# The last LayerNorm, gate products and placement moved into the mixer's loop

### Which function is being tuned?

```python
def _L1_attn_ref(x, W_in, b_in, W_out, b_out, decay, mix):
    shifted = jnp.pad(x, ((0, 0), (1, 0), (0, 0)))[:, :-1]
    inp = mix * x + (1.0 - mix) * shifted
    h = jax.nn.relu(jnp.einsum('bsd,ed->bse', inp, W_in) + b_in)
    # scan over the sequence: state = state * decay + h_t
    return jnp.einsum('bsd,ed->bse', states, W_out) + b_out

def _L1_ffn_ref(x, Wg, bg, W1, b1, W2, b2):
    xf = x.reshape(-1, Hd)
    logits = xf @ Wg + bg
    idx = jnp.argmax(softmax(logits), axis=-1)
    h = gelu(jnp.einsum('th,ehi->tei', xf, W1) + b1)
    y = jnp.einsum('tei,eih->teh', h, W2) + b2
    return the y of expert idx

...
x = x + _L1_attn_ref(_layernorm(x), ...)
x = x + 0.5 * _L1_ffn_ref(_layernorm(x), ...)
```

### What was edited?

The stage r = 3 of the four route functions is gone. Its work on chunk c is spread over the mixer's loop, which runs 13 iterations in place of 10: statistics and normalisation in iteration c + 3, turning, gate products and choice in iteration c + 4, counting and slots of a group of two chunks in the iteration behind. GpSimd issues the scatters of groups 0 and 1 between its residual additions, those of groups 2 and 3 behind them. The mixer's PSUM banks shrink from eight to six (turning alternates between two, not four), so that the gate work has one bank for turning, one for products and one each for turned logits and counts. The scaled shifted input (`OLD`) has one buffer in place of two; ScalarE makes it ahead of the ReLU and VectorE mixes ahead of the scan. VectorE makes the tables at the mixer's end.

```diff
 def pe_mixer(k):
-    for n in range(NC + 2):
+    at = R3 * NT // 2
+    for n in range(NC + BEHIND + 1):
...
-                if pair >= 4:
-                    nc.tensor.wait_ge(s.mix_xt, pair - 3)
+                if pair >= 2:
+                    nc.tensor.wait_ge(s.mix_xt, pair - 1)
...
+        if r3_group_of(n - 1) is not None:
+            pe_count(k, R3, r3_group_of(n - 1))
+        cr = r3_chunk(n)
+        for m in range(KD):
+            if cr is not None:
+                pe_r3_turn(k, 2 * cr + m)
+            c = n - 1
...
                 ins.then_inc(s.mix_h, 1)
+            if cr is not None:
+                pe_r3_logits(k, 2 * cr + m)
         c = n - 2
...
+            if half == 0 and cr is not None:
+                for m in range(KD):
+                    pe_r3_back(k, 2 * cr + m)
+
+def pe_r3_turn(k, p):
+    nc.tensor.wait_ge(s.xn, R3 * NT + 2 * p + 2)
+    if p % 2:
+        nc.tensor.wait_ge(s.xtr, at + p)
+    else:
+        nc.tensor.wait_ge(s.mix_tmp, min(2 * (p // 2 + BEHIND - 2), 2 * NC))
...
+    for i in range(2):
+        for c in range(KD):
+            ins = nc.tensor.transpose(k.bank[5][...], k.XN[:, 2 * p + i, c * P:(c + 1) * P], k.IDENT[:, :])
+
+def pe_r3_logits(k, p):
+    nc.tensor.wait_ge(s.xtr, at + p + 1)
+    if p:
+        nc.tensor.wait_ge(s.lt, at + p)
...
+    for c in range(KD):
+        ins = nc.tensor.matmul(k.bank[6][0:E, 0:2 * P], k.WG[1][:, c, :], t.XTR[...], ...)

 def act_mixer(k):
-    for n in range(NC + 1):
+    for n in range(NC + BEHIND + 1):
         # chunk n: normalise, evict the turned tokens, as before
+        if cr is not None:
+            act_r3_turned(k, 2 * cr)
         # OLD of chunk n (was behind the ReLU)
+        ahead = r3_chunk(n, BEHIND - 1)
+        if ahead is not None:
+            nc.scalar.wait_ge(s.r3_stat, ahead + 1)
+            nc.scalar.activation(k.SD[...], k.MV[...], ACT.Sqrt, ...).then_inc(s.r3_std, 1)
+        for m in range(KD):
+            if m and cr is not None:
+                act_r3_turned(k, 2 * cr + 1)
             # ReLU of chunk n - 1, half m
+            if cr is not None:
...
+                nc.scalar.activation(t.LT[:, p % 2, :], k.bank[6][0:E, 0:2 * P], ACT.Copy).then_inc(s.lt, 1)
+        if ahead is not None:
+            nc.scalar.wait_ge(s.r3_scale, ahead + 1)
+            for tile in range(4 * ahead, 4 * ahead + 4):
+                act_normalise(k, tile, k.XN[:, tile, 0:D]).then_inc(s.xn, 1)

 def dve_mixer(k):
-    for n in range(NC + 2):
+    for n in range(NC + BEHIND + 1):
+        ahead = r3_chunk(n, BEHIND - 1)
+        if ahead is not None:
+            dve_r3_statistics(k, ahead)
+        if r3_group_of(n - 1) is not None:
+            dve_rows(k, R3, r3_group_of(n - 1))
         # the mixer's own additions and statistics, as before
         # INP of chunk n (was behind the scan)
+        if ahead is not None:
+            nc.vector.wait_ge(s.r3_std, ahead + 1)
+            # reciprocal and shift of chunk ahead
         # scan of chunk n - 1, bias of chunk n - 2
+        if r3_group_of(n) is not None:
+            dve_choose(k, R3, r3_group_of(n))
+    dve_tables(k)
+
+def dve_r3_statistics(k, c):
+    nc.vector.wait_ge(s.mix_x, 2 * c + 2)
+    # bn_stats and bn_aggr of tiles 4c to 4c + 3

 def pool_mixer(k):
...
+        if o in (2 * BEHIND, 2 * BEHIND + 4):
+            pool_send(k, R3, (o - 2 * BEHIND) // 4, k.slots1)
         nc.gpsimd.wait_ge(s.mix_tmp, o + 1)
         # residual addition o
+    for g in range(2, NG):
+        pool_send(k, R3, g, k.slots1)
```

More of the change, by code:

```diff
@@ L114 @@
     "qb_in0 qb_in1 sign_d sign_a acc sum nf n2 ctx "
-    "mix_in scal mix_xn mix_turned mix_xt mix_zero mix_edge mix_old mix_inp mix_h mix_ht mix_state mix_o mix_tmp mix_x"
+    "mix_in scal mix_xn mix_turned mix_xt mix_zero mix_edge mix_old mix_inp mix_h mix_ht mix_state mix_o mix_tmp mix_x "
+    "r3_stat r3_std r3_scale"
 ).split()
@@ L192, in plan @@
     k.top1.append(plan_moe1(Area(nc, "f_", w.at)))
-    k.LT = [k.top0[0].LT, k.top0[1].LT, k.top1[0].LT, k.top1[1].LT]
+    k.LT = [k.top0[0].LT, k.top0[1].LT, k.top1[0].LT]
     raw = k.XN[:, :, :].rearrange("p t d -> p (t d)")
@@ L272, in plan_mixer @@
     t.XT = m.take("x_T", [P, 2, KD, BANK + 1])
-    t.OLD, t.INP, t.HT, t.STATE = (m.take(n, [P, 2, KD, BANK]) for n in ("old", "mixed", "h", "state"))
+    t.OLD = m.take("old", [P, KD, BANK])
+    t.INP, t.HT, t.STATE = (m.take(n, [P, 2, KD, BANK]) for n in ("mixed", "h", "state"))
     t.WIN, t.WOUT = (m.take(n, [P, KD, D]) for n in ("w_in", "w_out"))
@@ L278, in plan_mixer @@
     t.TMPO = m.take("out_tmp", [P, 2, 2, D])
+    t.XTR = m.take("gate_tokens_T", [P, 2, KD * 2 * P])
+    t.LT = m.take("logits_T", [E, 2, 2 * P])
 def dve_add(k, stage, t):
@@ L387, in pe_route, with pe_count @@
             if 2 * (p + 1) % GROUP == 0:
[L388 to L394, removed]
+                pe_count(k, r, g)
+def pe_count(k, r, g):
+    nc, s = k.nc, k.s
+    before = group_banks(k, r, g)[1][:, 0:E * (GROUP + 1)].rearrange("p (e t) -> p e t", e=E)
+    nc.tensor.wait_ge(s.chosen, r * NG + g + 1)
+    nc.tensor.matmul(before, k.UTRI[:, :], k.CHOSEN[:, :, :], start=True, stop=False)
+    for q in range(1, GROUP + 1):
+        ins = nc.tensor.matmul(before[:, :, q:GROUP + 1], k.ONESB[:, :], k.CHOSEN[:, :, 0:GROUP + 1 - q],
+                               start=False, stop=(q == GROUP))
+    ins.then_inc(s.counted, 1)
 def act_route(k, r):
@@ L464, in dve_place, with group_banks, dve_choose @@
 def dve_place(k, r, g):
+    dve_choose(k, r, g)
+    dve_rows(k, r, g)
+def group_banks(k, r, g):
+    return (k.bank[7], k.bank[6]) if r == 3 else (k.bank[6 + g % 2], k.bank[5])
+def dve_choose(k, r, g):
     nc, s, step = k.nc, k.s, k.vs.step
@@ L484, in dve_place, with dve_rows @@
                                 ALU.subtract).then_inc(s.gaps, 1)
+def dve_rows(k, r, g):
+    nc, s, step = k.nc, k.s, k.vs.step
+    lo, hi = g * GROUP, (g + 1) * GROUP
+    over_t = lambda ap, n=GROUP: ap.unsqueeze(2).broadcast_to([P, E, n])
     start = k.POS[:, (g - 1) % 2, :, GROUP] if g else k.REGCOL[:, :]
     pos = k.POS[:, g % 2, :, :]
-    before = k.bank[5][:, 0:E * (GROUP + 1)].rearrange("p (e t) -> p e t", e=E)
+    before = group_banks(k, r, g)[1][:, 0:E * (GROUP + 1)].rearrange("p (e t) -> p e t", e=E)
     nc.vector.wait_ge(s.counted, r * NG + g + 1)
@@ L493, in dve_place @@
     step(nc.vector.tensor_tensor(k.TMP[:, :, :], k.CHOSEN[:, :, 0:GROUP], pos[:, :, 0:GROUP], ALU.mult))
-    step(nc.vector.tensor_reduce(k.r_slot[:, lo:hi], by_tile(k.TMP[:, :, :]), AX_X, ALU.add))
+    step(nc.vector.tensor_reduce(k.r_slot[:, lo:hi], k.TMP[:, :, :].rearrange("p e t -> p t e"), AX_X, ALU.add))
     nc.vector.tensor_copy(k.SLOT[:, lo:hi], k.r_slot[:, lo:hi]).then_inc(s.slot, 1)
@@ L541, in pool_route, with pool_send @@
     for g in range(NG):
[L542 to L549, removed]
+        pool_send(k, r, g, slots)
+def pool_send(k, r, g, slots):
+    nc, s = k.nc, k.s
+    lo, hi = g * GROUP, (g + 1) * GROUP
+    nc.gpsimd.wait_ge(s.slot, r * NG + g + 1)
+    nc.gpsimd.wait_ge(s.xn, r * NT + hi)
+    nc.gpsimd.tensor_copy(k.XN[:, lo:hi, D + 1], k.MV[:, lo:hi, 0])
+    k.ps.step(nc.gpsimd.tensor_copy(k.XN[:, lo:hi, D + 2], k.SD[:, lo:hi]))
+    for t in range(lo, hi):
+        nc.gpsimd.indirect_dma_start(out=slots, out_offset=bass.IndirectOffsetOnAxis(ap=k.SLOT[:, t:t + 1], axis=0),
+                                     in_=k.XN[:, t, :], in_offset=None).then_inc(s.scattered, 16)
 def sp_moe0(k, r):
@@ L1401, with r3_chunk, r3_group_of @@
 NCB = S // BANK
+BEHIND = 4
+R3 = 3
+def r3_chunk(n, behind=BEHIND):
+    return n - behind if 0 <= n - behind < NC else None
+def r3_group_of(n):
+    return (n - BEHIND) // 2 if 0 <= n - BEHIND < NC and (n - BEHIND) % 2 else None
 def pe_mixer(k):
     nc, s, t = k.nc, k.s, k.mx
-    for n in range(NC + 2):
+    at = R3 * NT // 2
+    for n in range(NC + BEHIND + 1):
         c = n
@@ L1410, in pe_mixer @@
                 nc.tensor.wait_ge(s.mix_xn, 2 * pair + 2)
-                if pair >= 4:
-                    nc.tensor.wait_ge(s.mix_xt, pair - 3)
+                if pair >= 2:
+                    nc.tensor.wait_ge(s.mix_xt, pair - 1)
                 for i in range(2):
                     for kk in range(KD):
-                        ins = nc.tensor.transpose(k.bank[pair % 4][:, (2 * kk + i) * P:(2 * kk + i + 1) * P],
+                        ins = nc.tensor.transpose(k.bank[pair % 2][:, (2 * kk + i) * P:(2 * kk + i + 1) * P],
                                                   k.LNR[:, pair % 3, i, kk * P:(kk + 1) * P], k.IDENT[:, :])
                 ins.then_inc(s.mix_turned, 1)
[L1418 to L1423, removed]
+        if r3_group_of(n - 1) is not None:
[5 more added lines that the diff above has]
+            c = n - 1
+            if 0 <= c < NC:
+                if m == 0:
+                    nc.tensor.wait_ge(s.mix_inp, c + 1)
+                    if c == 0:
```

(124 more changed lines are left out.)

5 lines of the change are left out of this document (1 added, 4 removed).

### What does the profiler show before the change?

The page is one execution under the profiler, slowest core; times in us unless marked ns, Lnnn a source line. Parts: engine busy times, 40 slices in busy tenths (PEclk is TensorE's granted clock), DMA queues, the critical chain, the costliest instruction groups (busy, mean ns, idle before and its releaser), DMA issues. The chain is left out here.

```text
span 1491.2 us, 29986 instructions
## 1 busy us (share of the span) xinstructions
PE 1086.0 (73%) x12088; PEld 893.1 (60%) x12088; DVE 959.4 (64%) x1541; ACT 809.9 (54%) x908; POOL 665.1 (45%) x648
## 2 busy tenths in 40 slices
PE   4464689468989989909988986374639956876597
PEld 2253575368888887608888883153318943543597
DVE  4212754799999973579999995223833437764365
ACT  4311444389999933249999995222613325553232
POOL 3744000736666630073666663745162430227244
PEclk9778699779999999959999998787768987997799
DMA  9667300402112100101212112265233441003343
GB/s 286 239 205 239 93 1 0 174 30 87 69 76 87 59 8 0 34 27 59 87 59 87 69 49 95 101 217 189 73 127 96 123 156 39 1 1 111 97 123 100
DMA packets 84587, 140.59 MB, mean 94 GB/s; under 512 B 10574, under 2 KB 71246, under 8 KB 79950
## 3 DMA queue, kind: packets, MB, share of 16 engines
q1 hardware_dynamic: 71396, 102.81, 21.4%
q0 software_dynamic: 13056, 35.87, 6.7%
HBM read 86.62 MB, written 56.27 MB: 96 GB/s over the span
## 5 line engine op out<-in xcount | busy, mean ns | idle before, releaser
L1176 ACT ACTIVATE b_signs<-b_q_everywhere,normed 128x2048 bf16<-128x2048 f32 x224 | 430.1, 1991 | 23.9 <-PE banks L1086 20.9
L1086 PE MATMUL banks<-b_value_parts,b_signs 128*128 128x102 bf16 x8192 | 392.6, 209 | 38.6 <-DVE b_signs L1316 36.5
L1086 PEld LDWEIGHTS banks<-b_value_parts,b_signs 128*128 128x128 bf16 x8192 | 376.5, 97 | 61.8 <-DVE b_signs L1316 56.7
L1316 DVE TENSOR_SCALAR b_signs<-b_q_everywhere,normed 128x2048 bf16<-128x2048 f32 x288 | 395.9, 1434 | 2.2 <-PE banks L1086 2.0
L548 POOL DMA_INDIRECT moe_slots<-normed,slot_of_token x128 | 124.0, 969 | 39.3 <-issue 33.2
L363 PE MATMUL banks<-identity,normed 128*128 128x128 f32 x256 | 50.2, 331 | 64.5 <-ACT normed L339 48.2
L1374 POOL TENSOR_TENSOR normed<-b_sums,normed 128x16 f32<-128x16 f32 x32 | 35.0, 1095 | 135.5 <-DVE b_sums L1327 135.5
L1350 POOL TENSOR_TENSOR b_signs<-b_signs,normed 128x1024 f32<-128x1024 f32 x8 | 22.0, 2755 | 161.0 <-DVE normed L1266 160.5
L312 DVE BATCH_NORM_STATS2 ln_stats<-residual 128x6 f32<-128x256 f32 x192 | 73.8, 419 | 18.6 <-DMA bg<-in_bg 7.5
L1078 PE MATMUL banks<-normed,ones_bf 128*128 128x408 bf16 x128 | 28.9, 350 | 69.5 <-DVE normed L1284 69.5
L363 PEld LDWEIGHTS banks<-identity,normed 128*128 128x128 f32 x256 | 32.7, 164 | 72.5 <-ACT normed L339 53.4
(11 more groups left out here) (253 smaller groups left out, 2474.2 us busy)
## 6 DMA issues: line engine op xcount, KB each, us to landing
b_q_everywhere<-q_rows SPq DMA_DIRECT2D x32, 1024.0 KB, 4.6
normed<-expert_rows SPq DMA_DIRECT2D x9, 1024.0 KB, 10.0
d_rows<-moe_slots SPq DMA_DIRECT2D x40, 129.5 KB, 2.1
f_rows<-moe_slots SPq DMA_DIRECT2D x40, 129.5 KB, 2.2
moe_slots<-a_empty SPq DMA_DIRECT2D x8, 518.0 KB, 8.0
a_rows<-moe_slots SPq DMA_DIRECT2D x16, 259.0 KB, 4.1
moe_empty_slots<-a_empty SPq DMA_DIRECT2D x8, 518.0 KB, 5.3
moe_slots<-moe_empty_slots SPq DMA_DIRECT2D x1, 4144.0 KB
```

The lines of the kernel that those rows point to most:

```text
L1086: ins = nc.tensor.matmul(banks[qt // QPB][:, qt % QPB * VP:(qt % QPB + 1) * VP], t.SG[:, (hh * TB + kt) % RING, qt * P:(qt + 1) * P], t.VO ...
L1176: nc.scalar.activation(t.SG[:, g % RING, :], t.QB[:, hh % 2, :], ACT.Sign, bias=t.NKT[:, kt, hh % H:hh % H + 1]).then_inc(s.sign_a, 1)
L1316: nc.vector.tensor_scalar(t.SG[:, g % RING, :], t.QB[:, hh % 2, :], t.KTM[:, kt, hh % H:hh % H + 1], 2.0, ALU.is_gt, ALU.mult).then_inc(s. ...
```

### How long did it take before?

| | |
|---|---|
| median of 3 runs | 1492.64 us (1490.37 to 1494.28) |
| the profiled execution | 1492.67 us, span 1491.2 us |
| mean granted TensorE clock | 0.883 |
| busy share of the span | PE 73%, DVE 64%, ACT 54%, POOL 45% |

### Faster or slower?

Slower: a run takes 0.76% more time than it did.

The changed kernel takes 1504.66 us (median of 4 runs, 1500.1 to 1507.73) against 1493.44 (4 runs, 1490.37 to 1494.28): a ratio of 1.0076, with an interval of 1.0044 to 1.0109. It is slower, by 0.8%.

What follows compares the result with a forecast made beforehand. It took mixer and the LayerNorm, gate and placement stage as standing in series, TensorE full in the loop: 38 us gained behind the mixer less 25 us of loop cost saves 13, giving 1480 us, range 1466 to 1493.

Steps and rivals of the forecast that it cites:

- new order of the mixer's work: Mixer's loop, early on: taking the mixed input ahead of the scan frees about 3 us.
- gate work and scatters in the loop: Six shared mixer iterations: 22 us of added TensorE pieces and 6 us allowed for scatters ahead of residual additions.
- what is left behind the loop: Behind the mixer: only the last group's path remains, 25.4 us of 63.4, a gain of 38.
- TensorE full: Mixer's undisturbed iterations: TensorE already filled by 0.98 + 3.44 + 3.45 = 7.9 us, one piece behind the other.
- 22 us of TensorE's time: Six shared mixer iterations: each chunk's gate products, small transposes and counting add perhaps 3.7 us, 22 us in all.
- 6 us of waiting: Mixer's loop: two groups' scatters precede additions that VectorE's statistics need; 6 us allowed, mostly in the short last iteration.
- What remains from the last residual addition to the last scatter: Behind the mixer: the last chunk's path of 15 us plus eight scatters of 10.4, so 25.4 us.
- The path to the first of the last eight scatters: Behind the mixer: the last chunk's four tiles, statistics to counting in sequence, 15 us against 22.0 for eight tiles.
- the eight scatters: End of placement: the last group's eight GpSimd scatters, back to back, add 10.4 us.
- The strongest way to the other side: Six shared iterations: engines wait 3 us more in each, scatters block additions 5 us more, giving 1502 us; slower: 0.13.

### Why was the prediction wrong?

The prediction was 1480 us, 13 us faster; the kernel became 11 us slower (1504.66 against 1493.44 us, ratio 1.0076, 1.0044 to 1.0109). Below, the seam is the stretch from the mixer's first turning of tokens to the first expert product, the loop its part up to the end of the mixer's last output product, and the tail the rest.

**The main cause.** The moved LayerNorm makes the mixer's loop wait. VectorE evicts a chunk's last output product at the end of one iteration; GpSimd then adds it to the residual, 2.5 us for the two additions of a chunk. VectorE's first work in the next iteration is the statistics of just that chunk, so it stands still for those additions, and the mixer's own additions, statistics, mixed input, scan and bias stand behind it in its program. ScalarE's square root of these statistics stands ahead of the mixer's ReLU and waits with it. In the changed kernel VectorE's waits for the additions sum to 12.7 us, the longest 4.6 us, where scatters stand ahead of the additions. Three timings show the size of it (ratios are to the kernel before as it ran beside each). With the mixer's new order alone and no LayerNorm in the loop, the kernel took 1486.31 us, 0.9945 of before. With the LayerNorm added and nothing else, it took 1500.75 us, 1.0046 of before, and the loop grew from 81.1 to 98.0 us: 10.7 us of it TensorE standing idle, 6.2 its busy time with the same 256 matmuls, at a granted clock of 0.85 in place of 0.91. With statistics, scale and normalisation one iteration later, when the additions have long been made, it took 1487.35 us, 0.9961 of before, and the loop was 84.7 us. Moving ScalarE's normalisation alone did nothing (1503.06 us, loop 97.2), so it was the late statistics that held the loop up, and not the work that ScalarE was given. The Trainium skill, page "Perfetto Trace Analysis", section "Tensor Engine Instruction (MATMUL, LD_WEIGHTS)", says that "ACT/DVE/GPSIMD are strict FIFO"; the trace agrees: with the normalisation alone moved, statistics that waited 2.02 us start at 1287.13, and the mixer's own addition behind them, which needs nothing of them, starts only at 1288.92.

The sum of the prediction, term by term, on the seam (159.90 us before, 167.85 after):

| term | predicted, us | measured, us | from |
|---|---|---|---|
| new order of the mixer's work | -3 | -7.45 | seam 152.45 with the new order alone, less 159.90 |
| LayerNorm in the loop | no term | +16.8 | seam 169.28 with the LayerNorm added, less 152.45 |
| gate work and scatters in the loop | +28 | +29.2 | loop 127.2 after, less 98.0 with the LayerNorm alone |
| what is left behind the loop | -38 | -30.65 | tail 40.64 after, less 71.29 with the LayerNorm alone in the loop |
| sum | -13 | +7.9 | |

- **The LayerNorm had no term: this step failed, and it turned the sign.** The prediction called TensorE full, from one undisturbed iteration (over the whole loop of before it was idle for 16.4 of 88.8 us), and costed what TensorE was given. It had VectorE's statistics wait for additions only where scatters stand ahead of them. Statistics, scale and normalisation give TensorE nothing, and with the LayerNorm alone there were no scatters in the loop; yet the statistics waited in every iteration that had them, 1.4 to 2.0 us each, and TensorE was idle for 24.8 us of the loop in place of 14.1. Nor did the LayerNorm's leaving shorten the tail: 71.3 us with it and without. VectorE and ScalarE were not full, but their order of work made them late, and TensorE waited for normalised input (7.8 us at once in one iteration).
- **The cost of the gate work in the loop was right in size.** The prediction allowed 22 us of TensorE's time and 6 of waiting. Between the loop with the LayerNorm alone and the changed one, TensorE's busy time grew by 22.9 us (73.18 to 96.11) and its idle time by 6.3. That the 6 us of waiting came from scatters ahead of additions, as the prediction had it, is not shown: issuing them one chunk of additions later brought no gain (1505.62 us).
- **The new order gained more than the 3 us forecast: 7.45.** Direction right, size low. Of the 7.7 us by which the loop became shorter, 5.4 are TensorE's same 256 matmuls at a granted clock of 0.91 in place of 0.85, which the prediction had no term for. That run holds mixed input ahead of the scan, the scaled shifted input ahead of the ReLU, one buffer less and six banks; which of them gives the gain was not separated.
- **What remains from the last residual addition to the last scatter was put at 25.4 us, and is 31.4.** The path to the first of the last eight scatters was put at 15 us, for the last chunk alone, and took 21.6; the eight scatters were right, 9.8 us against 10.4. Two chunks, not one, still had to be turned and multiplied behind the loop. Three of the four gate products ran for 1.86 to 1.89 us each where the loop's take 1.03: the granted clock from 1361.1 to 1370.1 was 0.53, nearly all of it the lower level of 1.2 GHz. And the last normalisation stood 4.9 us ready (1364.1 to 1369.03) behind ScalarE's evictions for the chunk before. Another 1.6 us stand behind the last scatter, where the experts' reads now wait for GpSimd's drain: from the last scatter to the first expert product there are 7.2 us, before there were 5.6.
- **The strongest way to the other side came within 3 us of the time (1502) with the right kind of mechanism in the wrong place; that the number came so close is luck.** It had the engines, in one order, waiting on each other in the six iterations that share mixer and gate work. They do wait, but the bulk of it, 16.8 us, comes with the LayerNorm and without a single gate product in the loop.

A first explanation, formed after the result, fell: it took each of TensorE's idle spots for a loss by itself. Moving the late scale and shift of the LayerNorm, the counting product or the scatters, each alone, gave 1.0067, 1.0089 and 1.0069 of before; all three together 1.0042 (1.0017 to 1.0066), where 13 to 17 us had been counted as idle. A wait of 7.8 us became one of 3.9 and one of 2.5 right behind it.

What stays open: whether the gate work and scatters in the loop are worth anything by themselves. In the profiled executions they cost 29.2 us of loop and give 30.65 us of tail, 1.4 us in all, and the two ratios (1.0046 with the LayerNorm alone, 1.0076 with everything) have intervals that overlap. The profiled execution of the changed kernel is its fastest, so the table explains 8 of some 11 us. The LayerNorm's 16.8 us were measured without gate work in the loop; the later statistics in the full changed kernel, which would show their share there, were not tried.

### What carries over to other kernels?

When work is moved into a loop, cost it on every engine, not only on the one that looks full, and ask of each moved instruction when its input was asked for: here a consumer at the head of an iteration, whose producer was started last thing in the one before, held up what stood behind it on its engine. One more iteration of distance brought 12.5 us of loop back at nearly the same work. When several waits of one engine are shortened and the time hardly moves, suspect symptoms, and take the parts of the change out one by one. Ask too what the stage that the work leaves is bound by: here it did not get shorter.

### What did the runs show of the hardware?

A small VectorE instruction took more than ten times its time beside GpSimd's additions. In the kernel with scale and shift early, counting later and scatters later, VectorE's subtraction (two inputs in SBUF) shows 2.90 us; its neighbours of the same shape take 0.21 and 0.22:

```profile
1325.78 0.21 DVE L493 TENSOR_TENSOR logits<-banks,bg 128x64 f32<-128x64 f32 x1
...
1326.33 2.90 DVE L496 TENSOR_TENSOR route_tmp<-logits,r_max 128x64 f32<-128x64 f32 x1
1329.26 0.22 DVE L497 TENSOR_TENSOR score<-route_tmp,rank_of_expert 128x64 f32<-128x64 f32 x1
```

GpSimd's timeline at that moment:

```profile
1326.65 2.49 POOL L1709 TENSOR_TENSOR residual<-residual,e_out_tmp 128x512 f32<-128x512 f32 x2
```

The subtraction ends at 1329.23, just behind the two additions (1329.14). The Trainium skill, page "SBUF — State Buffer", section "Who interferes with whom", says that a VectorE instruction with two SBUF inputs contends with a GpSimd instruction that reads SBUF. The trace agrees, with 2.90 us in place of 0.2; in the changed kernel's last group, where GpSimd stood idle, the same subtraction took 0.24 us (1377.94). It came up where the scatters had been moved behind the additions, so that choices and additions fell together: an order that frees one engine can make two others stand in each other's way.

GpSimd's issue of an indirect DMA, mostly 0.97 us inside the changed kernel's loop, shows 1.68 to 1.97 us in three cases there (1307.34, 1312.37, 1341.89); behind it all sixteen take 0.96 to 1.00. That VectorE's work causes it was not tested.
